# The gate's second product moved from VectorE to GpSimd in a state-space mixer

## The diff under test

The product with `zs` leaves VectorE's `gate` and becomes a function of GpSimd, `gated`, with the same operands and the same signal `s_g`. In GpSimd's loop the second half of chunk c-1 stands first in pass c, and the first half of chunk c stands after `norm2(c - 1)` and ahead of `chunk_inputs(c + 1)`.

```diff
@@ GpSimd
+                def gated(c, i):
+                    u, tiles = c // 2, slice(4 * i, 4 * i + 4)
+                    was_read(pool, ("zpair", u, 3))
+                    pool.wait_ge(y_free[i], c + 1)
+                    y = yg[:, c % 2, tiles, :]
+                    nc.gpsimd.tensor_tensor(y, y, zs[u % 2][:, tiles, tokens(c)], ALU.mult).then_inc(s_g, 1)
...
                 for c in range(-1, CHUNKS + 1):
+                    if c > 0:
+                        gated(c - 1, 1)
                     if c >= 0 and c % 2 == 0 and c // 2 + 1 < UNITS:
                         carries(c // 2 + 1)
...
                     if c > 0:
                         norm2(c - 1)
+                    if 0 <= c < CHUNKS:
+                        gated(c, 0)
                     if c + 1 < CHUNKS:
                         chunk_inputs(c + 1)
@@ VectorE, gate(c, i)
                     nc.vector.tensor_tensor(y, y if c in later else Dx[u % 2][:, tiles, tokens(c)], t,
                                             ALU.add).then_inc(y_free[i], 1)
-                    was_read(dve, ("zpair", u, 3))
-                    dve.wait_ge(y_free[i], c + 1)
-                    nc.vector.tensor_tensor(y, y, zs[u % 2][:, tiles, tokens(c)], ALU.mult).then_inc(s_g, 1)
```

## The program it belongs to

```python
state = state * dA_t[..., None, None] + (dt_t[..., None] * x_t)[..., None] * B_t[:, :, None, None, :]
y_t = jnp.einsum('bghps,bgs->bghp', state, C_t)
...
y = ys.transpose(1, 0, 2, 3, 4) + D.reshape(G, Hg)[..., None] * x
y = y.reshape(B, L, D_SSM)
g = y * jax.nn.silu(z)
g = g * jax.lax.rsqrt(jnp.mean(jnp.square(g), axis=-1, keepdims=True) + EPS) * norm_w
out = g @ W_out
```

## Where the time went without the edit

| what | value |
|---|---|
| time before, median of 3 | 1376.32 us (1373.14 to 1380.41) |
| profiled execution, its own time | 1379.3 us |
| span of its profile | 1377.6 us |
| busy over the span: TensorE, VectorE, ScalarE, GpSimd | 86%, 64%, 44%, 32% |
| busy from 34 to 740 us: TensorE | 636.16 of 706 us |
| the same: VectorE, ScalarE, GpSimd | 549.54, 453.38, 191.76 us |
| granted TensorE clock, 34 to 740 us | 0.95 |
| VectorE's gate product (L1047) | 32 operations, median 692 ns |

### Its profile

The page is one execution under the profiler, slowest core; times in us unless marked ns, Lnnn a source line. Parts: engine busy times, 40 slices in busy tenths (PEclk is TensorE's granted clock), DMA queues, the critical chain, the costliest instruction groups (busy, mean ns, idle before and its releaser), DMA issues. The chain is left out here.

```text
span 1377.6 us, 21044 instructions
## 1 busy us (share of the span) xinstructions
PE 1187.6 (86%) x6582; PEld 719.4 (52%) x6582; DVE 878.1 (64%) x1645; ACT 606.7 (44%) x1289; POOL 442.8 (32%) x408
## 2 busy tenths in 40 slices
PE   4679999989999989999897447999999999999950
PEld 2456566665666656666564234444444444444420
DVE  3768868698687885977866483444444444444427
ACT  1346666756668565776565122222222222222210
POOL 3021222332314224142143222444444444444420
PEclk8879999999999999999997657999999999999985
DMA  9452222332224223232210297968897998955558
GB/s 334 141 187 64 63 80 86 110 90 61 85 86 126 70 76 89 87 96 68 77 51 26 93 350 303 321 144 229 275 342 217 330 282 242 280 94 91 95 107 329
DMA packets 97249, 216.17 MB, mean 157 GB/s; under 512 B 18912, under 2 KB 43744, under 8 KB 92144
## 3 DMA queue, kind: packets, MB, share of 16 engines
q1 hardware_dynamic: 71696, 159.59, 33.9%
q0 software_dynamic: 18848, 46.02, 15.6%
q10 hardware_dynamic: 6592, 9.13, 1.9%
HBM read 168.26 MB, written 46.45 MB: 156 GB/s over the span
## 5 line engine op out<-in xcount | busy, mean ns | idle before, releaser
L1673 PE MATMUL bank<-wr,xT 128*128 x672 | 303.0, 593 | 0.2 <-issue 0.2
L528 PE MATMUL bank<-hT,wring 128*128 128x256 f32 x1152 | 285.3, 400 | 13.7 <-DVE sq L1150 5.5
L528 PEld LDWEIGHTS bank<-hT,wring 128*128 128x128 f32 x1152 | 223.2, 200 | 55.8 <-issue 14.9
L1673 PEld LDWEIGHTS bank<-wr,xT 128*128 128x128 f32 x672 | 127.8, 191 | 160.4 <-issue 160.4
L1631 POOL DMA_INDIRECT acc_d<-yo,idx x82 | 130.1, 1587 | 242.2 <-DVE yo L1762 242.2
L1740 DVE TENSOR_TENSOR gu<-bank,br 128x512 f32<-128x512 f32 x84 | 58.1, 691 | 219.5 <-PE bank L1673 219.5
L1179 DVE TENSOR_TENSOR M<-M,cbm 128x1024 f32<-128x1024 f32 x128 | 165.7, 1294 | 36.4 <-ACT M L764 35.3
L759 ACT ACTIVATE M<-bank 128x512 f32<-128x512 f32 x256 | 139.1, 600 | 105.2 <-PE bank L490 105.2
L1722 ACT ACTIVATE at<-bank 128x256 f32<-128x256 f32 x83 | 31.8, 383 | 337.9 <-PE bank L1680 337.9
L1689 PE MATMUL bank<-wr,at 128*128 x328 | 154.3, 593 | 0.0
L764 ACT ACTIVATE M<-M 128x512 f32<-128x512 f32 x256 | 148.5, 641 | 0.0
(11 more groups left out here) (238 smaller groups left out, 1629.5 us busy)
## 6 DMA issues: line engine op xcount, KB each, us to landing
wr<-in_wexp SPq DMA_DIRECT2D x32, 1536.0 KB, 9.3
wring<-in_w_in SPq DMA_DIRECT2D x40, 512.0 KB, 4.5
wring<-zw_d SPq DMA_DIRECT2D x32, 512.0 KB, 3.6
br<-in_bexp SPq DMA_DIRECT2D x32, 512.0 KB, 10.6
acc_d<-zero SPq DMA_DIRECT2D x2, 4352.0 KB, 19.0
x_in<-in_x SPq DMA_DIRECT2D x8, 512.0 KB, 5.0
x<-in_x SPq DMA_DIRECT2D x16, 256.0 KB, 4.5
x_d<-x SPq DMA_DIRECT2D x16, 256.0 KB, 4.6
```

Of the source, the lines that this page charges most:

```text
L528: last = nc.tensor.matmul(t[:, side * UT:(side + 1) * UT], w[:, k, side * P:(side + 1) * P], hT[:, k, :], start=(k == 0), stop=(k == KH - 1))
L1673: product = nc.tensor.matmul(GUB[c][:, :], xT[c][:, k * P:(k + 1) * P], part(wr, rings[u + LAG], k * 2 * FF, 2 * FF), start=(k == 0), stop ...
```

## Expected

The prediction took TensorE to bound the mixer, busy 636 of 706 us. First halves' waits of 37 + 20 = 57 us, less 5 us of VectorE gain, made net 52 us slower: 1428 us, range 1402 to 1452.

## On the chip

The kernel now needs 5.9% more time.

The kernel takes 1458.99 us with the change (median of 4 runs, 1457.06 to 1460.10), against 1378.37 us before (4 runs in the same comparison): a ratio of 1.0586, 95% interval 1.0556 to 1.0616, or 80.6 us more. The profiled spans, 1377.6 and 1456.5 us, differ by 78.9 us. The experts behind the mixer take as long as before (587.6 us from 790 us on, and 588.5 us from 868 us on); the loss lies in the mixer.

A forecast was written before the change was run, and what follows sets the result against it.

The forecast's parts named there:

- Slower, by the first half's wait behind the norm: Mixer: first-half product stands behind GpSimd's two operations finishing the chunk before; TensorE loses 5.3 or 2.8 us per chunk.
- 57 us of waits: First halves in the mixer: seven chunks of each kind, at 5.3 and 2.8 us, make 37 + 20 us.
- 5 us of gain: VectorE loses 32 operations, about 22 us; TensorE rarely waits for it, so some 5 us counted as gain.
- a wait of 3.7 us: Chunk 8's first half: Relu's half out near 470.6 us, against 466.94 for TensorE's outer product; taken as 2.8 us.
- The second half's product meets an idle GpSimd and costs about nothing: Second half of each chunk in the mixer: GpSimd is idle when its product comes, cost about nothing.
- Up to half of the wait of 1.68 us can hide the loss: Chunk 8: TensorE's present wait soon after the outer product hides up to half of it, so 3.7 becomes 2.8 us.
- Some 5 us gain from VectorE's relief: Mixer: of about 22 us taken off VectorE, some 5 us gained, as TensorE waits for VectorE only now and then.
- The rival: The experiments' main rival: GpSimd's added work itself, its length, reads beside VectorE's and delays; 1420 us or more, no chance given.

## Afterwards

### Why the prediction was right in its direction and too low in its size

The main cause of the 80.6 us is the place of the products in GpSimd's list. The same products on the same engine, only placed earlier in that list, took 1388.34 us instead of 1458.99. ScalarE works in order, so its square holds back the next Relu until GpSimd has multiplied, and TensorE's outer product needs that Relu: its waits for it rose from 6.8 to 59.7 us. About half of the loss is the waiting, and about half slower work behind it, most of that by a lower clock: over the mixer TensorE's idle time grew by 40.6 us, and its busy time for the same work by 37.4 us, as it worked at a granted clock of 0.50 for 134.9 us instead of 69.0.

- **"Slower, by the first half's wait behind the norm": right in the mechanism, its net size by luck.** The prediction had 57 us of waits less 5 us of gain, 52 us. With the first half alone on GpSimd the kernel took 1430.41 us, 53.1 more than the 1377.30 before. The terms inside met this sum by offsets: the 14 steps with such a wait grew by 39.3 us together, not 57; the steps right behind them grew by 27.8 us, most of it by a lower clock, which the sum did not have; and 24.4 us came back in later steps. For even chunks a wait of 3.7 us was said (taken as 2.8) and the steps grew by 3.6 to 4.4. For odd ones 5.3 was said and it was 1.5 to 2.8: in chunk 7 GpSimd's last norm operation ended 3.73 us behind the outer product of step 7 (457.34 to 461.07), not 7.24 us behind it as before (426.07 to 433.31). VectorE's part of the norm began 0.27 us behind that outer product instead of 2.63, and GpSimd's first operation on it took 1.50 us instead of 2.65.
- **"The second half's product meets an idle GpSimd and costs about nothing": wrong, the step of the sum that failed.** Putting that half back on VectorE gave 28.6 us; without it the sum's 1428 us would have stood against 1430.41. Even chunks behaved as said, their products began 0.14 or 0.15 us after VectorE's sum. In seven of the eight odd chunks they began 5.0 to 5.5 us after it, since GpSimd works in order: at the boundary to chunk 8 the sum was out at 470.25 us and GpSimd began the product at 475.27, because the next chunk's inputs stood ahead of it, waited until 471.76 for ScalarE's copy and then ran 1.55 and 1.93 us. The idle time of 8.44 us ahead of these inputs was no time free for the product; it was a wait inside the list. The trace before showed it: GpSimd stood idle there for the same copy (3.00 us) and did the inputs from 438.39 to 441.95 us. A product of 1.27 us, the square of 0.63 and half a Relu of 0.53 behind them end near 444.4, some 3.7 us after the outer product at 440.73; this estimate from the rows of before comes close to the 3.57 us measured.
- **The clock was left out.** The sum counted waits alone. At the boundary to chunk 8 TensorE's idle time of 3.57 us ended with a granted clock of 0.50, the 1.2 GHz level, and eight matmul records of the next step took 5.69 us against 3.70. The steps right behind the waits, with hardly any more idle time in them, grew by 40.5 us, most of it by the clock: 27.8 us behind the first halves' waits, where it fell from 0.98 to 0.72, and 12.7 behind the second halves', where it fell from 1.00 to 0.78. With extra products that kept TensorE at work in the waits, the waits staying, the clock held at 1.00 at that boundary and the kernel took 1441.75 us: 17.2 us less. The Trainium skill, "TensorE: Matmul & The Clock Gate", section "HAM oscillation — how this bites in real kernels", describes the same for waits on transfers: an engine that waits between bursts falls back to the low clock and starts the next burst cold. The trace agrees at this boundary, with 0.50 behind the wait; behind the wait of 1.64 us in chunk 7's first half the clock stayed at 1.00.
- **"Up to half of the wait of 1.68 us can hide the loss": right in kind, too small.** The wait of 1.68 us for VectorE's masked heads was gone as a whole. In the odd chunks' other steps TensorE's idle time shrank by 21.8 us and the steps by 24.4 us, which roughly offset the 27.8 us by which the steps right behind the first half's waits grew.
- **"Some 5 us gain from VectorE's relief": not seen.** With both products on GpSimd and placed early, TensorE waited 28.8 us for VectorE's masked heads, as against 28.0 before, and the kernel took 1388.34 us, still 0.8% more than before. Whether GpSimd's products beside VectorE's work took such a gain away again stays open.

The rival, GpSimd's work as such, has a share but not the main one. With VectorE making the products again and GpSimd doing idle ones of equal size in the same places the kernel took 1398.21 us, 20.9 above before. VectorE's masking products, which read two operands from SBUF, then took 177.9 us in all instead of 165.7. The Trainium skill, "SBUF — State Buffer", section "Who interferes with whom", says that a VectorE instruction with two operands in SBUF contends with a GpSimd instruction that reads SBUF. The trace agrees: with idle products on GpSimd, masking products beside which GpSimd did nothing took 1.21 us in the mean, and all 26 that took over 1.5 us, up to 2.90, lay beside work of GpSimd. Before the change 12 were that long, up to 2.62 us, all beside other work of GpSimd. How the rest of the 20.9 us divides between such blocking and later inputs from GpSimd stays open.

### What to carry to other kernels

Before moving an operation to an engine that looks idle, list what stands ahead of it there and what each of those waits for; then list what stands behind its consumer on the consumer's engine. A small operation behind a wait can cost that wait on every engine behind it: here products of 1.26 us and more, placed late, cost about 70 us more than the same ones placed early. Where TensorE is the limit, count a new wait of some us with the steps behind it, since they may run at the lower clock: here the slower work was about half of the loss.

### What the runs showed of the hardware that was not expected

More work on TensorE made the kernel faster: 165 extra products, 11 of which took 2.62 us, put into its waits, took 17.2 us off the time; the granted clock over the mixer was then 0.93 instead of 0.89. And GpSimd's product of 128x512 is not one length: 1.26 us at the shortest, 1.49 in the mean of the changed kernel and 2.12 in the median when placed early.
